# Splitting the first maximum of each period between ScalarE and VectorE

## The edit

Of the first maximum group of a period ScalarE copies the second head's bank of `mx` to the SBUF tile `copied`, ahead of the period's exponentials. VectorE reduces only the first head's bank in `mx`, then does the rest of a late `kd` or `q` block, then reduces `copied`. TensorE's second group waits for VectorE's reduction and for ScalarE's copy. Second groups are reduced whole, as before.

```diff
--- before.py
+++ after.py
@@ -203,6 +203,7 @@
         probs = sb("probs", [P, RING, 2, BANK])
         key_sum = [sb(f"key_sum{b}", [P, 2, BANK]) for b in range(2)]
         maxima = sb("maxima", [P, TILES, 2, 2])
+        copied = sb("copied", [P, BANK])
         neg_max = sb("neg_max", [P, TILES, 2, HD], BF16)
         shift, ones_row = sb("shift", [P, BANK], BF16), sb("ones_row", [P, P], BF16)
         raw, heads_out, inv_sum = sb("raw", [P, BANK]), sb("heads_out", [P, BANK]), sb("inv_sum", [P, BANK])
@@ -249,6 +250,7 @@
                 in_mx[name] = len(in_mx)
             for name in early + late:
                 in_misc[name] = len(in_misc)
+        in_copy = {name: i for i, name in enumerate(name for name in in_mx if name[0] == "max" and name[2] % 2 == 0)}
         in_misc[("token_sum", HALVES - 1)] = len(in_misc)
         in_mx[("token_proj", HALVES - 1)] = len(in_mx)
 
@@ -513,6 +515,8 @@
                     taken(("q", st, c))
                     pe.wait_ge(s["misc_free"], in_misc[("kd", st, 1)] + 1)
                 wait(pe, s["mx_free"], in_mx[name])
+                if i % 2 == 1:
+                    pe.wait_ge(s["mx_copied"], in_copy[("max", half, i - 1)] + 1)
                 max_pair(mx, half, i // 2, i % 2).then_inc(s["mx_full"], 1)
 
             def beside(name):
@@ -666,6 +670,11 @@
                     last = nc.scalar.copy(whole_k[1], misc[:, :])
                 last.then_inc(s["misc_free"], 1)
 
+            def copy_maximum(name):
+                act.wait_ge(s["mx_full"], in_mx[name] + 1)
+                wait(act, s["copy_reduced"], in_copy[name])
+                nc.scalar.copy(copied[:, :], mx[:, 1, :]).then_inc(s["mx_copied"], 1)
+
             def first_v(kt):
                 act.wait_ge(s["v_made"], kt + 1)
                 nc.scalar.copy(v[:, kt, C[0]], scores[1][:, kt % 2, :]).then_inc(s["v_copied"], 1)
@@ -739,6 +748,8 @@
             fetch(("row", 0))
 
             for n, (first, second, early, late) in enumerate(every):
+                for name in first:
+                    copy_maximum(name)
                 exponential(2 * n)
                 exponential(2 * n + 1)
                 for name in early:
@@ -816,10 +827,20 @@
             def find_maximum(name):
                 _, half, i = name
                 dve.wait_ge(s["mx_full"], in_mx[name] + 1)
-                nc.vector.tensor_reduce(maxima[:, i // 2, :, i % 2], mx[:, :, :], X, ALU.max
-                                        ).then_inc(s["mx_free"], 1)
+                if i % 2 == 0:
+                    nc.vector.tensor_reduce(maxima[:, i // 2, 0:1, 0], mx[:, 0:1, :], X, ALU.max
+                                            ).then_inc(s["mx_free"], 1)
+                else:
+                    nc.vector.tensor_reduce(maxima[:, i // 2, :, 1], mx[:, :, :], X, ALU.max
+                                            ).then_inc(s["mx_free"], 1)
                 if i == FIRST_MAXIMA - 1:
                     negate(half)
+
+            def reduce_copy(name):
+                _, half, i = name
+                dve.wait_ge(s["mx_copied"], in_copy[name] + 1)
+                nc.vector.tensor_reduce(maxima[:, i // 2, 1:2, 0], copied[:, :].unsqueeze(1), X, ALU.max
+                                        ).then_inc(s["copy_reduced"], 1)
 
             def rest_q(name):
                 _, st, c = name
@@ -981,6 +1002,8 @@
             for n, (first, second, early, late) in enumerate(every):
                 for name in first + behind_first:
                     fetch(name)
+                for name in first:
+                    reduce_copy(name)
                 for name in second:
                     fetch(name)
                 if n % UNIT_PERIODS == 2 and 6 <= n < 6 + UNIT_PERIODS * NORMAL:
@@ -2081,7 +2104,7 @@
 bias_made chain_hi chain_lo chain_normal chain_turned v_fetched cleared data_dve data_hi data_lo data_normal data_root
 data_turned data_var eps_ready exp_done ffn_loaded filled first_free first_full first_ka first_lo ident0 ident_ready
 inv_stored inv_sum_ready inverted k_lead ka_ready key_block_added keys_added last_inverted last_keys last_scaled misc_free misc_full
-mx_free mx_full neg_max_ready normalised pair_loaded q_lead raw_ready scores_ready sum_cols_ready v_copied v_made
+mx_free mx_full mx_copied copy_reduced neg_max_ready normalised pair_loaded q_lead raw_ready scores_ready sum_cols_ready v_copied v_made
 w_hi_ready w_out_loaded w_split weighed wv_hi_ready wv_split y_added expert_out gate_rows gates_hi gates_lo hidden_sum outs select gated attended
 bias1 condensed cont_hi cont_lo dec_bias decode_sum decoded encoded eout1 ffn_dve gap gap1 gates gates1 gates1_T
 gates1_turned gates_turned gk gk_made gram gram_sum hidden1 hidden1_sum logits logits1 mix mix_made mixed ones_behind
```

## The program it belongs to

```python
x = x + _layernorm(_L0_attn_ref(_layernorm(x), ...))       # x: (2, 1024, 128); the change acts here
x = x + _layernorm(_L0_ffn_ref(_layernorm(x), ...))
x = x + _layernorm(_L1_attn_ref(_layernorm(x), ...))
x = x + _layernorm(_L1_ffn_ref(_layernorm(x), ...))
# _L0_attn_ref, 16 heads of 64:
qkv = data @ W_qkv + b_qkv                                  # q, k, v per head
scores = einsum('nqhd,nkhd->nhqk', q, k)
attention = softmax(scores / sqrt(64), axis=3)
out = einsum('nhql,nlhd->nqhd', attention, v) @ W_out + b_out
```

## The kernel as it stood

| | |
|---|---|
| time, median of 3 | 478.2 us (477.76 to 478.57) |
| profiled execution | 478.53 us; span of its slowest core 476.7 us |
| TensorE matmul busy | 448.1 us (94%) |
| VectorE busy | 282.1 us (59%) |
| ScalarE busy | 243.2 us (51%) |
| GpSimd busy | 319.2 us (67%) |
| granted TensorE clock, mean | 0.991 to 0.992 on all cores |

### Its profile

One profiled execution on the slowest core, in us unless ns is written; L12 is line 12 of the kernel. 1 busy time (PEld: TensorE's weight loads), 2 busy tenths in 40 slices (PEclk: granted clock), 3 DMA queues, 4 the chain that ended last, 5 costly groups with the idle time before them and its releaser, 6 DMA issues.

```text
span 476.7 us, 7778 instructions; the slowest of 8 cores (474.1 to 476.7 us)
## 1 busy us (share of the span) xinstructions
PE 448.1 (94%) x2931; PEld 233.8 (49%) x2931; DVE 282.1 (59%) x559; ACT 243.2 (51%) x362; POOL 319.2 (67%) x189
## 2 busy tenths in 40 slices
PE   3989999999999999999999999999997999978995
PEld 2444444444454454445445454554554453534895
DVE  6776455655655575566657566555479436693433
ACT  4754445555554546545454545545535665412654
POOL 4468698979779797978987997899964935000000
PEclk9999999999999999999999999999999979999999
DMA  4100010201021010106101000110004900000000
GB/s 129 25 13 0 2 34 2 62 2 33 2 44 35 2 29 4 36 1 85 29 7 33 5 23 3 35 23 2 24 1 100 256 0 1 1 0 2 0 1 11
DMA packets 30936, 13.08 MB, mean 27 GB/s; under 512 B 17450, under 2 KB 27828, under 8 KB 30900
## 3 DMA queue, kind: packets, MB, share of 16 engines
q1 hardware_dynamic: 30900, 12.60, 11.4%
HBM read 12.34 MB, written 0.19 MB: 26 GB/s over the span
## 4 chain that ended last, share of the span: by engine, by line
PE 81%; DVE 12%; ACT 3%; issue 1%; DMA 1%; POOL 1%; SPq 0%; DVEq 0%; POOLq 0%
PE pv L454 24%; PE scores L433 15%; PE mx L387 9%; PE misc L363 5%; DVE maxima L819 3%; PE misc L491 3%; DVE stats_half L1096 2%; PE misc L370 2%; PE misc L464 2%; PE scores L439 2%; PE A_half L1652 2%; PE B_half L1652 1%; PE B_half L1524 1%; DMA b_qk<-in_L_attn_b_qkv_dram 1%; DVE y L875 1%
## 5 line engine op out<-in xcount | busy, mean ns | idle before, releaser
L1086 POOL TENSOR_TENSOR key_sum<-key_sum,probs 128x1024 f32<-128x1024 f32 (+1 forms) x96 | 221.4, 2307 | 40.1 <-ACT probs L680 32.6
L819 DVE TENSOR_REDUCE maxima<-mx 128x2 f32<-128x1024 f32 x120 | 146.8, 1223 | 108.9 <-PE mx L387 108.8
L680 ACT ACTIVATE probs<-scores 128x1024 f32<-128x1024 f32 x128 | 124.3, 1023 | 61.6 <-PE scores L433 49.4
L454 PE MATMUL pv<-probs,v 128*64 128x512 f32 x512 | 122.9, 600 | 0.0
L454 PEld LDWEIGHTS pv<-probs,v 128*64 128x64 f32 x512 | 33.3, 136 | 57.9 <-issue 48.7
L1086 POOL TENSOR_TENSOR key_sum<-probs 128x1024 f32<-128x1024 f32 (+1 forms) x16 | 37.4, 2338 | 8.8 <-ACT probs L680 8.8
L433 PE MATMUL scores<-q_odd,keys 64*128 64x512 f32 x256 | 41.9, 405 | 0.0
L387 PE MATMUL mx<-keys,q_odd 64*128 64x512 f32 x128 | 32.6, 507 | 0.3
L433 PE MATMUL scores<-q_hi,keys 64*128 64x512 f32 x128 | 26.7, 413 | 0.0
L433 PEld LDWEIGHTS scores<-q_odd,keys 64*128 64x128 f32 x256 | 24.0, 186 | 4.6 <-ACT probs L680 0.8
L698 ACT CAST shift<-misc 128x512 bf16<-128x512 f32 x16 | 9.4, 587 | 32.8 <-PE misc L406 32.8
(11 more groups left out here) (350 smaller groups left out, 681.6 us busy)
## 6 DMA issues: line engine op xcount, KB each, us to landing
inv_sum<-inv_sums SPq DMA_DIRECT2D x28, 128.0 KB, 3.0
w_raw<-in_L_ffn_W_dram SPq DMA_DIRECT2D x8, 256.0 KB, 6.4
w<-in_L_ffn_W_dram SPq DMA_DIRECT2D x8, 256.0 KB, 7.1
sum_cols<-row_sum SPq DMA_DIRECT2D x56, 1.0 KB, 1.7
x<-in_L_attn_data_dram SPq DMA_DIRECT2D x4, 128.0 KB, 2.7
w_raw<-in_L_attn_W_qkv_dram SPq DMA_DIRECT2D x4, 128.0 KB, 3.5
wv<-in_L_attn_W_qkv_dram SPq DMA_DIRECT2D x2, 256.0 KB, 5.3
w_raw_odd<-in_L_attn_W_qkv_dram SPq DMA_DIRECT2D x4, 128.0 KB, 2.8
```

What stands on the lines that cost most here:

```text
L454: last = nc.tensor.matmul(pv[HALF[h], :], v[:, kt, cols], probs[:, u % RING, h, :], start=kt == 0, stop=kt == KEY_TILES - 1)
L680: nc.scalar.activation(probs[:, u % RING, :, :], scores[u % 2][:, :, :], ACT.Exp, scale=HD ** -0.5).then_inc(s["exp_done"], 1)
L819: nc.vector.tensor_reduce(maxima[:, i // 2, :, i % 2], mx[:, :, :], X, ALU.max).then_inc(s["mx_free"], 1)
L1086: nc.gpsimd.tensor_tensor(key_sum[half % 2][:, heads, :], old, probs[:, u % RING, heads, :], ALU.add).then_inc(s["keys_added"], 1)
```

## Timing with the edit

Run time went down by 2.7%.

The changed kernel takes 465.24 us (median of 4 runs, 464.42 to 465.68), the kernel before 478.2 us (477.76 to 478.57): a ratio of 0.9727, 95% interval 0.9707 to 0.9747, or 13.0 us less. The span of the slowest core went from 476.7 to 462.4 us. (Longer executions, as a rule by 8 to 12 us and with a granted clock near 0.95 on some cores, are left out, one of the kernel before at 509.97 us and, in the later runs, all seven of it and all but one of each experiment; so each experiment is told by one execution and by the length of its attention on core 0, where the granted clock was 0.992 to 0.995 in every trace used, also in that of the kernel without the copy, an execution of 474.93 us.)

What follows compares the result with a forecast made beforehand. TensorE was taken to bound the attention, so only stretches of its stream count. Gains of 8.5 us (second groups), 1.7 us (q blocks) and a little for y made 10 us; less 2 to 3, this gave 470.5 us, range 465.5 to 477.

Steps and rivals of the forecast that it cites:

- the wait costs 0.19 us in six of eight periods: TensorE's second maximum group in the attention: starts without its wait on VectorE in 45 of 60 periods, 45 x 0.19 = 8.5 us.
- 2 to 3 us taken off because ScalarE's copy leaves only 0.2 us behind a `q` block: In 15 periods with a q block, the copy ends about 0.2 us before the weight load; 2 to 3 us off the gain.
- the earlier rest of a `q` block, 0.25 us in 7 pairs of heads: The rest comes up to 0.5 us sooner, freeing TensorE's projection from 0.25 us of waiting; 1.7 us in 7 pairs.
- "a little more" where `y` is added late: Where y is added late in the attention, a little gain beyond the q block's 1.7 us; no size given.
- half a maximum takes 0.62 us: VectorE's share before the second group is halved to about 0.62 us, ending near 215.33 in 214.71's period.
- exponentials up to 0.2 us later: ScalarE's exponentials start up to 0.2 us later, but are used a period later.
- The way to the other side: ScalarE's copy comes later than VectorE's whole maximum did, with later exponentials and maxima: 480 us; chance of slower 0.08.

## Looking back

### Why the forecast had the way right and the gain too small

The forecast was 470.5 us (465.5 to 477), a gain of 8 us; the kernel takes 465.24 us, 0.3 us below the range and a gain of 13.0 us. In each period TensorE puts two groups of rough scores into the same two PSUM banks, and the second group has to wait until the first one has been taken out. The main cause of the gain is that this wait has ended: a second group took 0.42 us behind VectorE's reduction of both banks and takes 0.23 us now that ScalarE copies one of them, in three of four periods. In 7 periods TensorE's projection also no longer waits for VectorE's last step on a `q` block (the rest of the block), which now comes sooner. Both lie on TensorE's own stream, which fills the attention, and the attention shrank from 310.1 to 297.2 us. With ScalarE's copy done twice, so that the release was as late as before, the second groups went from 0.23 back to 0.45 us and the attention to 307.3 us.

- **Right in mechanism, a little too small: the wait costs 0.19 us in six of eight periods.** The forecast was 45 x 0.19 = 8.5 us. From the start of one first group to the start of the next, a period with neither the rest of a `q` block nor a late addition to `y` became 0.20 to 0.22 us shorter on core 0; 45 times 0.21 us is 9.5 us. The trace shows where they were lost: after the change the weight load runs 0.22 to 0.23 us ahead of the matmul in 44 of the 45, behind the scores still in work; behind a wait both start together. The Trainium skill, TensorE: Matmul & The Clock Gate, Step-by-step: what each phase is for, says that weight loads can be pulled ahead of matmuls in flight, which fits these two orders.
- **Wrong: 2 to 3 us taken off because ScalarE's copy leaves only 0.2 us behind a `q` block.** The margin was sized well (in the trace the copy ends at 127.31 us, and the second group's weight load is at 127.52), but a margin is not a cost: with copy, wait and extra reduction left out the attention takes 297.2 us, the same as with them. Without this deduction the sum would have stood at 468 us. This is the step that failed most; the terms below that were sized too small make up most of the other 3 us.
- **Too small: the earlier rest of a `q` block, 0.25 us in 7 pairs of heads.** From the start of the first group to the products with v behind the projection that waits for the rest, the kernel before took 3.60 us and the changed one 3.07 us. Of these 0.53 us, 0.21 are the second group's, and 0.32 us the rest's: the 0.25 us of idle time and 0.07 us by which the projection itself became shorter (1.09 to 1.02 us). That is 2.2 us, not 1.7. That this term is real is shown by the kernel in which VectorE reduces the copy ahead of the rest: its attention takes 302.5 us, 5.3 us more.
- **Not sized: "a little more" where `y` is added late.** In 6 pairs VectorE adds a projection to `y` ahead of the first maximum. From the start of that period's first group to the start of the next, the gain is 0.35 us, 0.14 us beyond the 0.21, which makes 0.8 us. The trace of before had it: VectorE's `y` and maximum stood in the chain there. With 9.5, 2.2 and 0.8 the sum is 12.5 of the attention's 12.9 us; another 0.3 us come from the one second group that still waits, in the second period, whose wait became shorter by more than the others'.
- **Wrong, without effect: half a maximum takes 0.62 us.** It takes 0.69 us, since 512 columns cost 690 ns and 1,024 cost 1,221 ns, a fixed part of about 0.16 us each. The Trainium skill, VectorE: DVE Perf Modes, The TRN2 errata — SBUF-src ops pay a fixed extra latency per instruction, gives (N+151)/0.96 ns for an addition of N fp32 elements; taken over to the maxima of the 512 copied columns in SBUF, an estimate by it is 691 ns, and the trace has 681 ns. VectorE's busy time rose from 282.1 to 288.9 us, off TensorE's stream.
- **Wrong, without effect: exponentials up to 0.2 us later.** In the periods with the rest of a `q` block they start 1.23 us behind the start of the first group in both kernels (214.17 to 215.40 before, 126.03 to 127.26 after), and on core 0 no period differs by more than 0.03 us: the copy fits into ScalarE's idle time before the scores are done.

The way to the other side, a copy later than the whole maximum had been, did not come about; with the copy taken twice it nearly did, at 477.01 us.

### What to carry to other kernels

Where one engine's stream is full, look for groups of the same instructions, behind the same kind of work, that take two different times in the chain: here the longer ones carried a wait although the engine showed no idle time, and the difference times their number was nearly what ending the wait brought. The work ahead has to be alike: the first groups, behind other products than the second ones, take 0.43 us in both kernels even where VectorE had long been done (one starts at 121.26 us in the changed kernel, and VectorE had been idle since 119.31). A release that came 0.2 us before it was needed cost nothing here, so take nothing off for a narrow margin unless a row shows the wait it becomes. If such a split also lets the other engine reach sooner some work that the full stream waits for, put that work ahead of the part that nobody waits for: that order was worth 5.3 us here.

### What the runs showed that was not expected

- A wait that ended only at the end of the running matmuls cost 0.2 us here, and with it the weight load was no longer ahead. In the kernel before, TensorE counted as busy all the same: between 29 and 339 us 306.3 of 310 us, and still the second groups lost 0.2 us each. The busy share could not show it; the chain's 0.42 and 0.23 us did.
- VectorE reduces 512 columns from PSUM in 690 ns and from SBUF in 681 ns: reading the bank from SBUF saves it next to nothing, and two halves take longer than the 1,221 ns of one whole maximum. What the copy gives is the earlier release of the bank and the earlier rest of the late block.
